# Cross-attention scores from bf16 parts in 128x32 column tiles

### Which function is being tuned?

```python
q = (queries @ Wq + bq).reshape(B, L, H, E)      # B=8, L=256, H=16, E=8
k = (keys @ Wk + bk).reshape(B, S, H, E)         # S=512
v = (values @ Wv + bv).reshape(B, S, H, E)
scores = jnp.einsum('blhe,bshe->bhls', q, k)
A = jax.nn.softmax(scale * scores, axis=-1)
V = jnp.einsum('bhls,bshd->blhd', A, v)
out = V.reshape(B, L, H * E) @ Wo + bo
```

### Which lines change?

q and k are each split into three bf16 parts (`NP`) instead of two fp32r parts. Eight products of parts (`NTERM`) are kept, so that 8 terms x 8 elements fill 64 rows, and two heads fill 128: the stationary k holds a pair of heads (`U` = 8 pairs), the moving q holds both heads' columns, with zeros in the other head's rows. VectorE writes the high part and a remainder; GpSimd makes the middle and the low part from it. The parts go to DRAM term by term in twelve writes; q's blocks are read straight into `qst`, whose zeros are set once at the start, in two reads, and k in one. The score matmuls become four 128x32 column tiles each. The load of `xrow` is issued earlier in an iteration. The columns of the q and k weights are permuted to match.

```diff
-    qsplit = sb("qsplit", [P, 2, S], F32R)
-    ksplit = sb("ksplit", [P, 2, SC], F32R)
+    qsplit = sb("qsplit", [P, NP, S], BF16)
+    ksplit = sb("ksplit", [P, NP, SC], BF16)
...
-    kst = sb("kst", [P, 2, G, SC], F32R)
-    qrep = sb("qrep", [P, G, S])
-    qst = sb("qst", [P, 2, G, J, S], F32R)
+    kst = sb("kst", [P, 2, U, SC], BF16)
+    qst = sb("qst", [P, 2, U, 2, S], BF16)
...
-    qd = nc.dram_tensor("q_parts", [2, P, S], F32).ap()
-    kd = nc.dram_tensor("k_parts", [2, P, SC], F32).ap()
+    qd = nc.dram_tensor("q_parts", [2, NTERM, P // 2, S], BF16).ap()
+    kd = nc.dram_tensor("k_parts", [2, NTERM, P // 2, SC], BF16).ap()
```

SyncE:

```diff
                 load_x(i + 2)
-                if isinstance(i, int) and i < 0:
-                    sp.wait_ge(xb_ready, i + 2)
-                    load_rows(i + 2)
+                sp.wait_ge(xb_ready, i + 2)
+                load_rows(i + 2)
...
-                sp.wait_ge(taken[BANK["q2"]], number("q2", i))
-                sp.dma_start(qd.rearrange("c p s -> p c s"), qsplit[:].bitcast(F32)).then_inc(qd_in, 16)
-                sp.wait_ge(taken[BANK["k2"]], number("k2", i))
-                sp.dma_start(kd.rearrange("c p s -> p c s"), ksplit[:].bitcast(F32)).then_inc(kd_in, 16)
+                sp.wait_ge(qlow_ready, i + 2)
+                for half in range(2):
+                    for part in range(NP):
+                        here = [t for t in range(NTERM) if Q_PARTS[t] == part]
+                        sp.dma_start(qd[half, here[0]:here[-1] + 1].rearrange("t p s -> p t s"),
+                                     qsplit[64 * half:64 * half + 64, part:part + 1, :].broadcast_to([64, len(here), S])).then_inc(qd_in, 16)
+                if not isinstance(i, int) or i >= 0:
+                    sp.wait_ge(kst_in, 16 * (i + 1))
+                sp.wait_ge(klow_ready, i + 2)
+                for half in range(2):
+                    for first in range(0, NTERM, NP):
+                        n = min(NP, NTERM - first)
+                        sp.dma_start(kd[half, first:first + n].rearrange("t p s -> p t s"),
+                                     ksplit[64 * half:64 * half + 64, 0:n, :]).then_inc(kd_in, 16)
             if "y2" in steps and "T0" not in steps:
                 sp.wait_ge(o_out, 64 * i)
...
                 sp.dma_start(oT[:], od.rearrange("(n e) g j s -> (e g j) n s", n=2)).then_inc(att_in, 16)
-            if "qk1" in steps and (not isinstance(i, int) or i >= 0):
-                sp.wait_ge(xb_ready, i + 2)
-                load_rows(i + 2)
             if "k2" in steps:
-                sp.wait_ge(qd_in, 16 * (i + 2))
-                if not isinstance(i, int) or i >= 0:
-                    sp.wait_ge(qst_ready, i + 1)
-                for c in range(4):
-                    sp.dma_start(qrep[32 * c:32 * c + 32],
-                                 qd[c // 2].rearrange("(g r) s -> r g s", g=G)).then_inc(qrep_in, 16)
-                sp.wait_ge(kd_in, 16 * (i + 2))
+                sp.wait_ge(qd_in, PARTS_IN * (i + 2))
...
                 if not isinstance(i, int) or i >= 1:
                     sp.wait_ge(scores_done, CH * i)
-                for c in range(4):
-                    sp.dma_start(kst[32 * c:32 * c + 32, q].bitcast(F32),
-                                 kd[c % 2].rearrange("(g r) s -> r g s", g=G)).then_inc(kst_in, 16)
+                for half in range(2):
+                    sp.dma_start(qst[64 * half:64 * half + 64, q, :, half, :],
+                                 qd[half].rearrange("t (e u) s -> (t e) u s", u=U)).then_inc(qst_in, 16)
+                sp.wait_ge(kd_in, PARTS_IN * (i + 2))
+                sp.dma_start(kst[:, q], kd.rearrange("h t (e u) s -> (h t e) u s", u=U)).then_inc(kst_in, 16)
```

TensorE, in `scores`:

```diff
             for jj in range(J // 2):
-                last = mm(psS[:, c % 2, jj * 2 * S:(jj + 1) * 2 * S], kst[:, p, g, kt * P:(kt + 1) * P],
-                          qst[:, p, g, 2 * jj:2 * jj + 2, :])
+                u = J // 2 * g + jj
+                for n in range(P // 32):
+                    last = mm(psS[32 * n:32 * n + 32, c % 2, jj * 2 * S:(jj + 1) * 2 * S],
+                              kst[:, p, u, kt * P + 32 * n:kt * P + 32 * n + 32], qst[:, p, u], tile_position=(0, 32 * n))
```

VectorE (`split`) and GpSimd:

```diff
-            took(name, V.scalar_tensor_tensor(dst[:, 1, :], bank[:, 0:n], bias, dst[:, 0, :].bitcast(F32),
-                                              ALU.add, ALU.subtract))
+            took(name, V.scalar_tensor_tensor(rest[:], bank[:, 0:n], bias, dst[:, 0, :], ALU.add, ALU.subtract))
...
             if "k2" in steps:
+                wait_apart(pool, w, taken[BANK["q2"]], number("q2", i))
+                Q.tensor_copy(qsplit[:, 1, :], qrest[:]).then_inc(qmid_ready, 1)
+                wait_apart(pool, w, qmid_ready, i + 2)
+                Q.tensor_tensor(qsplit[:, 2, :], qrest[:], qsplit[:, 1, :], ALU.subtract).then_inc(qlow_ready, 1)
+                wait_apart(pool, w, taken[BANK["k2"]], number("k2", i))
+                Q.tensor_copy(ksplit[:, 1, :], krest[:]).then_inc(kmid_ready, 1)
+                wait_apart(pool, w, kmid_ready, i + 2)
+                Q.tensor_tensor(ksplit[:, 2, :], krest[:], ksplit[:, 1, :], ALU.subtract).then_inc(klow_ready, 1)
...
-                for j in range(J):
-                    last = Q.tensor_scalar(qst[:, 1 - p, :, j, :], qrep[:], w["place"][:, j:j + 1], 1.0, ALU.mult, ALU.mult)
-                last.then_inc(qst_ready, 1)
...
+        Q.memset(qst[:].rearrange("p b u h s -> p (b u h s)").bitcast(F32), 0.0).then_inc(qst_cleared, 1)
```

More of the change, by code:

```diff
@@ L18 @@
 G, J = 4, 4
+NP = 3
+K_PARTS = (0, 1, 2, 0, 1, 2, 0, 1)
+Q_PARTS = (0, 0, 0, 1, 1, 1, 2, 2)
+NTERM = len(K_PARTS)
+U = H // 2
 SCALE = 1.0 / float(E) ** 0.5
@@ L218, in attention @@
     ctxb = sb("ctxb", [P, SC])
-    qsplit = sb("qsplit", [P, 2, S], F32R)
-    ksplit = sb("ksplit", [P, 2, SC], F32R)
-    sq = sb("sq", [P, S], F32R)
-    sk = sb("sk", [P, SC], F32R)
-    kst = sb("kst", [P, 2, G, SC], F32R)
-    qrep = sb("qrep", [P, G, S])
-    qst = sb("qst", [P, 2, G, J, S], F32R)
+    qsplit = sb("qsplit", [P, NP, S], BF16)
+    ksplit = sb("ksplit", [P, NP, SC], BF16)
+    qrest = sb("qrest", [P, S])
+    krest = sb("krest", [P, SC])
+    sq = sb("sq", [P, S], BF16)
+    sk = sb("sk", [P, SC], BF16)
+    kst = sb("kst", [P, 2, U, SC], BF16)
+    qst = sb("qst", [P, 2, U, 2, S], BF16)
     vaug = sb("vaug", [P, 2, KT, H, 32])
@@ L271, in attention @@
     qhigh_ready, khigh_ready, rden_ready = sem("qhigh_ready"), sem("khigh_ready"), sem("rden_ready")
+    qmid_ready, kmid_ready, qlow_ready, klow_ready = (sem(n) for n in ("qmid_ready", "kmid_ready", "qlow_ready", "klow_ready"))
     o_out, att_in, aT_ready = sem("outputs_out"), sem("outputs_in"), sem("aT_ready")
@@ L279, in attention @@
     heads_ready, vaug_cleared = sem("heads_ready"), sem("vaug_cleared")
-    kd_in, qd_in, kst_in, qrep_in, qst_ready = (sem(n) for n in ("kd_in", "qd_in", "kst_in", "qrep_in", "qst_ready"))
+    kd_in, qd_in, kst_in, qst_in, qst_cleared = (sem(n) for n in ("kd_in", "qd_in", "kst_in", "qst_in", "qst_cleared"))
+    PARTS_IN = 16 * 2 * NP
     scores_done, probs_ready, pv_done, o_taken = (sem(n) for n in ("scores_done", "probs_ready", "pv_done", "o_taken"))
@@ L328, in one @@
                 q = 1 - p
-                for n in (number("k2", i), number("q2", i), 64 * (i + 1), 16 * (i + 2), CH * i, 64 * i, i - 1, number("v2", i)):
+                for n in (i + 2, PARTS_IN * (i + 2), 16 * (i + 1), 32 * (i + 1), CH * i, 64 * i, i - 1, number("v2", i)):
                     sp.compute_val(n)
                 if not isinstance(i, int) or i >= 0:
-                    sp.wait_ge(kst_in, 64 * (i + 1))
-                    sp.wait_ge(qrep_in, 64 * (i + 1))
-                sp.wait_ge(taken[BANK["q2"]], number("q2", i))
-                sp.dma_start(qd.rearrange("c p s -> p c s"), qsplit[:].bitcast(F32)).then_inc(qd_in, 16)
-                sp.wait_ge(taken[BANK["k2"]], number("k2", i))
-                sp.dma_start(kd.rearrange("c p s -> p c s"), ksplit[:].bitcast(F32)).then_inc(kd_in, 16)
+                    sp.wait_ge(qst_in, 32 * (i + 1))
+                sp.wait_ge(qlow_ready, i + 2)
[12 more added lines that the diff above has]
+                                     ksplit[64 * half:64 * half + 64, 0:n, :]).then_inc(kd_in, 16)
             if "y2" in steps and "T0" not in steps:
@@ L344, in one @@
                 sp.dma_start(oT[:], od.rearrange("(n e) g j s -> (e g j) n s", n=2)).then_inc(att_in, 16)
-            if "qk1" in steps and (not isinstance(i, int) or i >= 0):
-                sp.wait_ge(xb_ready, i + 2)
-                load_rows(i + 2)
             if "k2" in steps:
-                sp.wait_ge(qd_in, 16 * (i + 2))
-                if not isinstance(i, int) or i >= 0:
-                    sp.wait_ge(qst_ready, i + 1)
-                for c in range(4):
-                    sp.dma_start(qrep[32 * c:32 * c + 32],
```

(51 more changed lines are left out.)

### What did one profiled run look like?

The page is one execution under the profiler, slowest core; times in us unless marked ns, Lnnn a source line. Parts: engine busy times, 40 slices in busy tenths (PEclk is TensorE's granted clock), DMA queues, the critical chain, the costliest instruction groups (busy, mean ns, idle before and its releaser), DMA issues. The chain is left out here.

```text
span 360.2 us, 7029 instructions
## 1 busy us (share of the span) xinstructions
PE 295.3 (82%) x2077; PEld 171.7 (48%) x2078; DVE 180.3 (50%) x533; ACT 174.4 (48%) x250; POOL 133.6 (37%) x184
## 2 busy tenths in 40 slices
PE   2655799999998999999999999999620599999930
PEld 1524354455454546456556554444310277777620
DVE  1344524458636647647647654412652137666550
ACT  2102376666655667666667656767200244444400
POOL 4044108026326126326326443310211016766764
PEclk9969899999998999999999999999965589999965
DMA  5109998293295068068068055000330223232000
GB/s 172 29 33 241 400 254 191 41 269 71 42 250 107 3 194 202 0 190 204 0 180 199 0 159 120 2 17 0 116 81 20 69 68 82 72 76 60 20 15 5
DMA packets 35693, 38.30 MB, mean 106 GB/s; under 512 B 3777, under 2 KB 27716, under 8 KB 35536
## 3 DMA queue, kind: packets, MB, share of 16 engines
q1 hardware_dynamic: 32528, 34.17, 37.2%
q0 software_dynamic: 1248, 2.14, 1.8%
q10 hardware_dynamic: 1888, 1.64, 1.5%
HBM read 26.50 MB, written 11.88 MB: 107 GB/s over the span
## 5 line engine op out<-in xcount | busy, mean ns | idle before, releaser
L505 ACT ACTIVATE p<-psS 128x1024 f32<-128x1024 f32 x128 | 131.0, 1024 | 68.7 <-PE psS L369 67.9
L369 PE MATMUL psS<-qst,kst 128*128 128x512 f32 x256 | 94.8, 452 | 0.0
L369 PE MATMUL psO<-p,vaug 128*32 128x256 f32 x1024 | 82.4, 394 | 0.4 <-ACT p L505 0.4
L369 PEld LDWEIGHTS psS<-qst,kst 128*128 128x128 f32 x256 | 38.7, 190 | 52.7 <-issue 49.3
L753 POOL TENSOR_SCALAR qst<-qrep,weights_sb 128x1024 fp32r<-128x1024 f32 x32 | 35.3, 1117 | 5.3 <-DMA qrep<-q_parts 5.3
L369 PEld LDWEIGHTS psO<-p,vaug 128*32 128x32 f32 x1024 | 20.2, 108 | 35.5 <-issue 19.4
L768 POOL DMA_INDIRECT slots<-x2s,slot x16 | 16.5, 1029 | 43.0 <-DVE slot L112 40.6
L1311 POOL DMA_INDIRECT out<-y,token x23 | 24.1, 1047 | 19.2 <-issue 10.3
L732 POOL TENSOR_TENSOR xb<-xrow,bias_rows_sb 128x256 f32<-128x256 f32 x8 | 5.9, 735 | 61.0 <-DMA xrow<-x 61.0
L1199 PE MATMUL psYs<-down_sb,hidT 128*128 x138 | 19.9, 282 | 2.2 <-DVE t L1186 2.2
L1262 ACT ACTIVATE silu<-psG 128x352 f32<-128x352 f32 x23 | 10.7, 463 | 22.1 <-PE psU L1199 19.0
(11 more groups left out here) (142 smaller groups left out, 423.8 us busy)
## 6 DMA issues: line engine op xcount, KB each, us to landing
kst<-k_parts SPq DMA_DIRECT2D x32, 256.0 KB, 5.4
k_parts<-ksplit SPq DMA_DIRECT2D x8, 512.0 KB, 3.6
qrep<-q_parts SPq DMA_DIRECT2D x32, 128.0 KB, 3.4
gu<-gate_up SPq DMA_DIRECT2D x1, 2816.0 KB, 12.6
ctxb<-ctxT SPq DMA_DIRECT2D x8, 256.0 KB, 6.6
q_parts<-qsplit SPq DMA_DIRECT2D x8, 256.0 KB, 2.6
xs<-slots SPq DMA_DIRECT2D x23, 66.0 KB
x_turn<-slots SPq DMA_DIRECT2D x23, 64.0 KB
```

Source lines behind the costliest of these rows:

```text
L369: return nc.tensor.matmul(out_, l, r, start=start, stop=stop, **k)
L505: nc.scalar.activation(p2[:, c % NP2, :], psS[:, c % 2, :], ACT.Exp, scale=SCALE, bias=-CEILING).then_inc(probs_ready, 1)
```

### How long did it take before?

| what | us |
|---|---|
| median of 3 runs | 362.03 (360.59 to 697.7) |
| span of the profiled execution | 360.2 |
| TensorE busy (matmul) | 295.3 (82%) |
| of it: score matmuls, 256 | 94.8 |
| of it: PV matmuls, 1024 | 82.4 |
| VectorE busy | 180.3 (50%) |
| ScalarE busy | 174.4 (48%) |
| of it: exponentials of scores, 128 | 131.0, with 68.7 idle before them |
| GpSimd busy | 133.6 (37%) |
| of it: spreading q, 32 | 35.3 |
| DMA queue of SyncE | 34.17 MB, 37.2% of 16 engines' span |

### Faster or slower?

Run time went up by 11.3%.

| what | before | after |
|---|---|---|
| median of the runs, us | 364.62 | 404.75 (402.29 to 409.98) |
| ratio, 95% interval | | 1.113 (1.106 to 1.121) |
| span of the profiled execution, us | 360.2 | 407.8 |
| time of the profiled execution, us | not given | 409.98 |
| TensorE busy, share of the span | 82% | 71% |

The kernel became 11% slower.

The account below looks back on a forecast made before the run. TensorE was taken to bound the steady attention, with ScalarE's exponential waiting for it. From 362 us, 23 won on scores, 28 lost to the late read and 2 at the start gave 369 us, 80% range 347 to 387.

Parts of the forecast that it names:

- the place: SyncE's queue: the read of oT issued behind twelve part writes instead of two, in batches 1 to 5 only.
- the size of the stall: TensorE at the output projection: near 4.8 us, plus perhaps 0.8 us on self-attention exponentials; 5 x 5.6 = 28 us.
- the lateness of the read: SyncE's read of oT leaves, and lands, about 5 us later, behind the added part writes.
- An issue was priced at 0.48 us: SyncE's queue: an issue takes 0.48 us, so ten more writes cost about 4.8 us.
- GpSimd's passes: Before the part writes: four new passes, two on 512 columns (a like pass took 1.04 us), mostly overlapping the first writes.
- the slack of 1.2 us: Between oT's quotient ending at 191.52 and the output projection starting at 192.74: 1.2 us to absorb a late read.
- the gain of 23 us on the chunks: Attention score matmuls in bf16 column tiles: 0.48 us instead of 0.66 a chunk, 0.18 us x 128 chunks.
- the start: Start of the kernel: GpSimd clearing and longer part writes add about 2 us.
- The rival: Column tiles spare PV the shape change, chunks reach 1.02 us, oT 2.5 us late: 344 us; over 2% faster: 0.27.

### Why was the prediction wrong?

The forecast was 369 us (347 to 387): 23 us won on the score matmuls, 28 us lost to a late read in five batches, 2 us lost at the start. Measured were 404.75 us. Times within a batch are counted from its q step, the matmul that makes q of the next batch; "PV" is the multiplication by v, and a chunk's "side step" is a matmul of another batch between its scores and PV.

**The main cause.** The change was 11% slower because SyncE issues the read of the last batch's attention outputs behind twelve writes of q's and k's parts, where there had been two. In five batches the read was issued 12.5 to 13.4 us after the q step instead of about 5, VectorE waited some 10 us for it, and TensorE waited 44.5 us in all for VectorE. With the read moved ahead of the writes, and nothing else, the kernel took 350.82 us instead of 404.75: 4% faster than before the change. With the two writes of the old kernel cut into twelve, same bytes, it took 391.51 us against 363.94.

**Right: the place.** The forecast named this queue, this read and the five batches. It also said that the late read delays the self-attention through VectorE's program order.

**Wrong: the size of the stall**, forecast as 5.6 us a batch, less 2.9 us won on the chunks, so 2.7 us; a steady batch grew from 27.2 to 37.2 us, by 10 (the five together by 44.6, because one of them was held up in the kernel before as well). Three terms of this were off.

The first and largest step that failed is the lateness of the read, taken as 5 us. It was in VectorE's hands 16.65 us after the q step instead of 7.92, 8.7 us later:

- An issue was priced at 0.48 us, read from a single write. The new ones took 0.57 to 0.78 us, 8.1 us for twelve against 0.9 for two, so 7.2 us and not 4.8.
- GpSimd's passes were taken as mostly hidden. The q writes started 4.2 us after the q step instead of 3.1.
- The read itself took 4.2 us from issue to use instead of 2.9, with the writes ahead of it; put ahead of them, 2.8.
- Against this, 1.0 us is saved: the old kernel's SyncE still waited that long for the outputs to land, which the longer queue hides.

The second is the slack of 1.2 us, read off between the end of VectorE's quotient and the start of the output projection. There was none in that place: the projection also waits until VectorE has taken the self-attention's v out of the same PSUM bank, and VectorE does that behind the quotient. In the kernel before this ended at 192.68, just ahead of the projection at 192.74:

```profile
192.26 0.42 DVE L589 TENSOR_TENSOR v<-psX,wvo 128x256 f32<-128x256 f32 x1
```

From the read's arrival to the projection it took 3.4 us instead of 3.9, so 0.4 us was made up, and the projection started 20.1 us after the q step, not 11.8: 8.3 us later, where the forecast amounts to 3.8.

The third is TensorE's clock, which the forecast left out. After 8.7 us without work TensorE worked at 0.50 of its clock (1.2 GHz) for 6.3 us, in which PV's eight matmuls took 1.08 us instead of 0.64. So the stretch from the projection to the next q step took 17.2 us instead of 15.4 in spite of faster scores; with the read put ahead, at full clock, it took 14.3. The forecast has this stretch 1.1 us shorter (0.8 us lost on the exponentials, 1.9 won on the chunks); it became 1.7 us longer.

The 8.3 and 1.7 us are the 10 us a batch. Of the 7.3 us that the forecast missed, 3.7 are the read, 0.8 the slack and 2.8 the stretch behind the wait.

**Too large: the gain of 23 us on the chunks.** In chunks without a side step the score matmuls shrank more than forecast: from 0.66 us to 0.44 instead of 0.48, and PV from 0.57 to 0.43, since both now use tiles of one shape. But such chunks come up against ScalarE's 1.02 us, and one with a side step went only from 1.57 us to 1.54. With the read ahead, a steady batch takes 25.5 us instead of 27.2, so 1.7 us and not 2.9, and the span behind the start is 16 us shorter. In the changed kernel the gain ahead of the projection went into the wait, and the gain behind it was less than the slow clock took.

The Trainium skill, "TensorEngine Tiling (Array Packing)", section "Key Properties", says that changing the tiling mode drains TensorE. The trace agrees: with the read ahead and full 128x128 score tiles (the kernel took 347.68 us) PV started 0.54 us after the scores and the scores 0.57 us after PV, with column tiles 0.43 each; where a 128x128 step stood between scores and PV the column tiles paid instead (1.54 us a chunk against 1.45).

**Too small: the start.** Forecast as 2 us, it cost 6.9. The q and k of the first batches go through the same long issue, and behind them the loads of the next batch and the weights of the experts; TensorE waited 4.8 us there for k's operand, which it had not done before. With the read ahead the start was still 5.8 us longer, with full score tiles besides 3.4, so how much of it is the queue is open.

**The rival** that the forecast named, 344 us from column tiles that spare PV the change of shape and a read only 2.5 us late, had its first half right for the chunks without a side step alone (16 us won behind the start with the read put ahead, not 28) and its second wrong.

Why a write of several terms takes 0.61 us and more to issue, and one of 48 whole rows 0.42, stays open; a smaller number of writes in the changed kernel was not tried.

### What carries over to other kernels?

When one transfer becomes several, look at what the issuing engine has to issue behind them: what bounds the kernel may be the next read in its program order, and the order is the first thing to change. Price a stall at the consumer: follow the in-order engine that waits (all it does next is late as well), and add what TensorE's clock takes after idling (here 17.2 us for a stretch that took 14.3 at full clock). A gain per operation counts only in those places where no other engine's floor (here 1.02 us of exponentials per chunk) is already near.

The Trainium skill, "DMA: Bandwidth & Descriptors", section "Rules for kernel authors", advises against splitting a transfer into two over disjoint partition halves and for one over 128 partitions. The change splits every write that way; the run with twelve writes in place of two shows what writes cut by partitions cost when something waits behind them: 27.6 us.

### What did the runs show of the hardware?

- Issuing one of the small DMAs of the attention mostly kept SyncE for 0.3 to 0.9 us. Back to back, writes of 48 or 32 whole rows took 0.42 us each, writes of two or three terms from 64 partitions 0.61 to 0.66 us (medians). The read of the outputs took 0.84 us right behind twelve writes of the second kind, 0.38 behind twelve of the first, and 0.39 ahead of them.
- One transfer for all of k's operand, 1 MB in 1 KB rows, took 0.38 us to issue, no more than a quarter of it had taken before (0.43): here the number of rows did not show in the issue, the number of transfers did. That is no rule: three loads of the experts' weights, of 384 to 512 KB, kept SyncE for 12 to 13 us together in both kernels, and no run shows why.
- Eight 128x32 bf16 column tiles of 512 columns and two 128x128 ones occupy TensorE alike: 0.43 to 0.44 us until the next matmuls start, where nothing of another tile shape follows.
